# First tiles of a graph network's dense build as two pairs per unit, and counts evicted with the source part outermost

## The chip, the cores and the metric

One core of one Trainium2 chip runs the program. The metric is the device time of one execution in microseconds (us). The kernel before takes 6864.65 us, the median of 3 runs (6863.25 to 6872.1).

## The reference

Four layers of a graph network over the same 200,000 edges between 6,250 nodes of 64 features, each followed by a layer norm of the sum of its input and its output:

```python
edge_index = jnp.stack([src, dst])
batch0 = jnp.zeros((6250,), jnp.int32)
x = _layernorm(x + _L0_gnn_ref(x, src, dst, L0_gnn_W, L0_gnn_b), axis=-1)
x = _layernorm(x + _L1_gnn_ref(x, edge_index, edge_attr_64, L1_gnn_u, batch0, ...), axis=-1)
x = _layernorm(x + _L2_gnn_ref(x, src, dst, edge_weight, L2_gnn_gamma), axis=-1)
x = _layernorm(x + _L3_gnn_ref(x, edge_index, L3_gnn_W, L3_gnn_b, ...), axis=-1)
```

Layers 0 and 3 add up, for every node, the rows of the nodes at the sources of its incoming edges (with weights that depend on degrees alone), layer 2 adds them up with `edge_weight`, and layer 1 puts every edge through a small network. The edges come sorted by `dst`, and low-numbered nodes have many more incoming edges than high-numbered ones.

## The kernel before, in words

So that layers 0, 2 and 3 are plain matrix products, the kernel first builds two dense matrices in HBM: `dense_c`, how many edges run from each source to each destination (bf16), and `dense_w`, the sum of their weights (f32). All that the change touches lies in this build, `build_dense` and what feeds it.

A source node is written as `LO * hi + low` with `LO` = 125 and 50 values of `hi`. Five destinations make a group (1,250 groups), two groups a block (`QUAD` = 2, 625 blocks), four groups a unit (`UNIT` = 4, 313 units). For every group one tile of up to 128 edges is always taken (a first tile, its keys and weights lie ready in `firsts`); a group with more edges takes further ones, two groups at a time. There are 591 of these further pairs, most of them in the early units. The names below are those of the loops: VectorE is DVE, TensorE PE, ScalarE ACT, GpSimd POOL.

For each unit, DVE waits until PE has used up the planes of the unit before the last (`first_used`, two slots), makes one-hot planes of all four tiles in one operation (L930 by L949) and their products with three bf16 parts of the weight in a second one (L935 by L951), and then goes through the further pairs of the unit (`more`): a one-hot and a product operation each, half as large. The first tiles' planes are tile `T` in the profile, and those of the further pairs are `X`. In a plane the tiles lie innermost: element n of tile t stands at `n * tiles + t`, so that neighbours of one tile are 4 elements apart in `T` and 2 apart in `X`, and `keys_view`, which takes every second of them, steps over 8 and 4.

PE does per tile one matmul for the counts (L1647, 250 columns) and six for the weights (L1655, 125 or 126 columns), each with its own load of a 128 x 128 stationary operand: 28 matmuls for the first tiles of a unit, 14 for a further pair. Counts and weights of a group share one PSUM bank; a unit has four of the eight. Before the counts of a block PE waits for `first_hots` and for the copies of the block four before (`block_copied`), and before the first weights for `first_products`.

ACT copies each finished block out of its two banks: the weights (L1418, 504 elements a partition, f32) and the counts (L1419, 500 elements, written as bf16 into `counts_out`, T1 or ACC, which print as `T` and `ACC`). A `counts_out` row has 50 source parts `h` of 250 nodes `d`; L1419 goes through it node by node and writes the 50 source parts of a node innermost, each 250 elements (500 bytes) from the last. After five blocks (a batch, L1410 to L1422) ACT copies the degrees (L1422) and loads the next offsets into registers (L391). SP then issues the batch's store to `dense_w` (L505), and after five batches that of the counts to `dense_c` (L510). DVE and PE load offsets (L391) once in two units.

The planes of the change are laid out by `products_of`, `planes_of` (L43 to L48), `hots_view`, `lows_view`, `keys_view` (L402 to L411) and `firsts` (L211), which ranges() and two ACT copies (L1402, L1403) fill once before the build.

Of the kernel before, what the change touches and what calls it, by code (L numbers as in the profile page):

```python
# [6 lines left out]
P = 128  # L7
# [13 lines left out]
LO = 125  # L21
# [21 lines left out]
def products_of(tiles):  # L43
    return tiles * (3 * LO + P - LO)


def planes_of(tiles):
    return products_of(tiles) + tiles * 3 * WCOLS  # L48


HOTS = QUAD * 3 * LO
PRODUCTS = products_of(QUAD)
PLANES = planes_of(QUAD)
KCOLS = COLS + 2 * QUAD
FIRSTS = UNITS * UNIT
# [58 lines left out]
def gnn_kernel(nc, xT, src, dst, weight, eaT, consts, counts, small, mats, wide, gamma_h, out):  # L114
# [9 lines left out]
    with ctx:  # L124
# [82 lines left out]
        first_planes = T12[:, 9440:9440 + SLOTS * planes_of(UNIT) // 2].bitcast(BF16).rearrange("p (s n) -> p s n", s=SLOTS)  # L207
        more_planes = X_full[:, 0:2 * SLOTS * PLANES // 2].bitcast(BF16).rearrange("p (s n) -> p s n", s=2 * SLOTS)
        iota2 = X_full[:, 3072:3072 + P].bitcast(BF16).rearrange("p (n t) -> p n t", t=QUAD)
        iota4 = X_full[:, 3200:3200 + 2 * P].bitcast(BF16).rearrange("p (n t) -> p n t", t=UNIT)  # L210
        firsts = NORM_full[:, 0:6 * FIRSTS // 2].bitcast(BF16).rearrange("p (k g) -> p k g", k=6)  # L211
# [52 lines left out]
        def slot_of(c):  # L264
# [70 lines left out]
                                 "row_first", "group_first", "group_last", "farno", "starts0", "starts1", "colno", "iota2", "iota4", "iota16", "back_no", "one_no", "group_row",  # L335
# [66 lines left out]
        def hots_view(plane, tiles):  # L402
            return plane[:, 0:2 * LO * tiles].rearrange("p (n t) -> p t n", t=tiles)


        def lows_view(plane, tiles):
            return plane[:, 2 * LO * tiles:products_of(tiles)].rearrange("p (n t) -> p t n", t=tiles)
# [309 lines left out]
        def _(dve):  # L717
# [46 lines left out]
            def ranges():  # L764
# [47 lines left out]
                fin(V.tensor_copy(iota4, iota_f.unsqueeze(2).to_broadcast([P, P, UNIT])))  # L812
# [91 lines left out]

                V.memset(firsts[:, :, GROUPS:FIRSTS], -1.0)
                for q in range(SETS):
                    keys, w = raw[:, q % 2, 0, :], raw[:, q % 2, 1, :]
                    to = firsts[:, :, 0:GROUPS].rearrange("p k (a q) -> p q k a", q=SPAN)[:, q, :, :]
                    step = lambda n: dve.wait_ge(firsts_step, q * 3 + n)
                    dve.wait_ge(firsts_copied, q + 1)  # L910
                    for j in range(2):
                        V.scalar_tensor_tensor(to[:, j, :], keys, -float(KEYS * q + LO * j), group_row, ALU.add, ALU.subtract)
                    if q:
                        step(0)
                    V.tensor_tensor(w_rest, w, to[:, 3, :], ALU.subtract).then_inc(firsts_step, 1)
                    step(1)
                    V.tensor_copy(to[:, 4, :], w_rest).then_inc(firsts_step, 1)
                    step(2)
                    V.tensor_tensor(to[:, 5, :], w_rest, to[:, 4, :], ALU.subtract).then_inc(firsts_step, 1)
# [4 lines left out]
            def build_dense():  # L924
                for tiles, planes in ((UNIT, first_planes), (QUAD, more_planes)):
                    V.memset(planes[:, :, products_of(tiles):planes_of(tiles)].rearrange("p s (k n) -> p s k n", k=3)[:, :, :, tiles * LO:tiles * WCOLS], 1.0)
                    V.memset(planes[:, :, 3 * LO * tiles:products_of(tiles)], 0.0)

                def one_hots(plane, tiles, iota, keys):
                    return V.tensor_tensor(plane[:, 0:3 * LO * tiles].rearrange("p (k n t) -> p k n t", k=3, t=tiles),  # L930
                                           iota[:, 0:LO, :].unsqueeze(1).to_broadcast([P, 3, LO, tiles]),
                                           keys.unsqueeze(2).to_broadcast([P, 3, LO, tiles]), ALU.is_equal)

                def products(plane, tiles, weights):
                    return V.tensor_tensor(plane[:, products_of(tiles):planes_of(tiles)].rearrange("p (k n t) -> p k n t", k=3, t=tiles)[:, :, 0:LO, :],  # L935
                                           plane[:, 2 * LO * tiles:3 * LO * tiles].rearrange("p (n t) -> p n t", t=tiles).unsqueeze(1).to_broadcast([P, 3, LO, tiles]),
                                           weights.unsqueeze(2).to_broadcast([P, 3, LO, tiles]), ALU.mult)

                def more(s, x):
# [3 lines left out]
                    one_hots(more_planes[:, x, :], QUAD, iota2, quad[:, 0:3, :]).then_inc(more_hots, 1)  # L943
                    dve.wait_ge(more_hots, s + 1)
                    products(more_planes[:, x, :], QUAD, quad[:, 3:6, :]).then_inc(more_products, 1)
# [596 lines left out]
        def _(pe):  # L1542
# [102 lines left out]
            def build_dense():  # L1645
# [14 lines left out]
                def more(s, x, bank):  # L1660
                    plane = more_planes[:, x, :]
                    pe.wait_ge(more_hots, s + 1)
                    for t in range(QUAD):
                        counts_of(plane, QUAD, t, bank + t, False)
# [264 lines left out]
```

## Time and profile before

| | |
|---|---|
| median of 3 runs | 6864.65 us (6863.25 to 6872.1) |
| profiled execution | 6866.24 us, its span 6864.5 us |
| granted TensorE clock over the span | 0.758 |
| busy: PE, PE's loads, DVE, ACT, POOL | 4765.2, 3754.0, 2697.2, 2113.9, 1953.9 us |
| chain that ended last, by engine | PE 28%, POOL 18%, ACT 13%, issue 13%, DVE 13%, DMA 10% |
| stretch of the dense build | about 200 to 2714 us |

The shares of the whole span mix stages. After the build come the first layer (to about 3.5 ms), the edge network (to about 5.6 ms), whose gathers make POOL's 18% of the chain, and two sweeps over `dense_w`. The stage of the build is the one to read for this change.

### The profile page before, as it was taken

The page shows a single profiled execution, that of the slowest core. Times are in us where ns is not written, and L with a number is a line of the kernel's source. Part 1 is how long each engine was busy: PE and PEld are TensorE (multiplying, and loading weights), DVE is VectorE, ACT ScalarE, POOL GpSimd, SP SyncE. Part 2 cuts the span into 40 slices and gives each one's busy share as a digit, 9 for nine tenths or more (in the row PEclk, how much of TensorE's full clock was granted, in tenths as well). Part 3 has the DMA queues.
Part 4 walks back from the last instruction along what each step waited for, and adds up shares of the span by engine and source line. Part 5 has one row for each costly group of instructions (what it writes and reads, how often), then busy time and mean ns, then how long its engine had stood idle before and what let it go on. Part 6 is the DMA issues. An engine that isn't in the chain of part 4 may idle for free.

```text
span 6864.5 us, 124436 instructions
## 1 busy us (share of the span) xinstructions
PE 4765.2 (69%) x39288; PEld 3754.0 (55%) x39289; DVE 2697.2 (39%) x4429; ACT 2113.9 (31%) x2050; POOL 1953.9 (28%) x2919
## 2 busy tenths in 40 slices
PE   1788988887656565998946666666666667747475
PEld 0567777776545455998934444444444443323275
DVE  8766666554322222112034444444444430030223
ACT  1135666788888886000011111111111100010100
POOL 2332222211000000000007777777777720000000
PEclk6899999997655656899975555555655569979887
DMA  2012222333334333788953333333333349969675
GB/s 74 8 48 62 70 95 77 103 110 116 112 118 131 116 113 110 311 345 338 389 99 84 78 78 78 78 79 79 80 78 78 78 160 418 404 250 418 247 281 195
DMA packets 443175, 1061.60 MB, mean 155 GB/s; under 512 B 127013, under 2 KB 285543, under 8 KB 414216
## 3 DMA queue, kind: packets, MB, share of 16 engines
q1 hardware_dynamic: 390985, 1003.20, 41.1%
q0 software_dynamic: 52096, 57.38, 4.3%
q8 instruction: 30, 0.49, 0.0%
q14 instruction: 64, 0.52, 0.0%
HBM read 815.58 MB, written 244.81 MB: 154 GB/s over the span
## 4 chain that ended last, share of the span: by engine, by line
PE 28%; POOL 18%; ACT 13%; issue 13%; DVE 13%; DMA 10%; ACTq 2%; DVEq 2%; SPq 1%; POOLq 0%
POOL WORK L694 18%; PE banks L1621 12%; PE banks L1655 9%; DMA T<-dense_w 8%; ACT T L1419 5%; ACT ACC L1419 4%; PE banks L1647 3%; PE banks L1706 2%; ACT WORK L1418 2%; DVE X L930 2%; ACTq L391 2%; DMA WORK<-table,idx 2%; DVE T L930 1%; DVE X L935 1%; DVEq L391 1%
## 5 line engine op out<-in xcount | busy, mean ns | idle before, releaser
L694 POOL DMA_INDIRECT WORK<-table,idx x1568 | 1486.1, 948 | 1349.5 <-DVE idx L1050 872.1
L1655 PE MATMUL banks<-T 128*128 128x125 bf16 (+1 forms) x7500 | 951.5, 299 | 0.0
L1655 PEld LDWEIGHTS banks<-T 128*128 128x128 bf16 x7500 | 899.1, 145 | 77.7 <-DVE T L935 42.9
L1621 PE MATMUL banks<-WORK,T 125*128 125x192 bf16 (+1 forms) x10000 | 837.0, 248 | 59.2 <-DVE WORK L1094 59.2
L1621 PEld LDWEIGHTS banks<-WORK,T 125*128 125x128 bf16 (+1 forms) x10000 | 834.6, 99 | 61.6 <-issue 59.5
L1578 PE MATMUL banks<-T,WORK 128*128 x1568 | 275.5, 294 | 767.3 <-DVE WORK L1006 767.3
L1419 ACT ACTIVATE T<-banks 125x500 bf16<-125x500 f32 x325 | 775.1, 2385 | 0.0
L1647 PE MATMUL banks<-T 128*128 128x250 bf16 x1250 | 363.7, 401 | 536.8 <-ACT T L1419 235.6
L1706 PE MATMUL banks<-T,WORK 125*64 125x391 f32 (+1 forms) x3200 | 574.0, 499 | 230.0 <-DMA T<-dense_w 188.6
L1418 ACT ACTIVATE WORK<-banks 125x504 f32<-125x504 f32 x625 | 498.9, 798 | 737.4 <-PE banks L1655 633.4
L1419 ACT ACTIVATE ACC<-banks 125x500 bf16<-125x500 f32 x300 | 716.2, 2387 | 0.0
L1476 ACT ACTIVATE WORK<-WORK 128x512 bf16<-128x512 f32 x196 | 123.5, 630 | 1811.4 <-DVE WORK L1030 1811.4
L1578 PEld LDWEIGHTS banks<-T,WORK 128*128 128x128 bf16 x1568 | 220.3, 140 | 798.1 <-issue 798.1
L654 POOL TENSOR_TENSOR T<-T 128x6 f32 x1182 | 347.6, 317 | 1074.0 <-DVE X L935 944.9
L930 DVE TENSOR_TENSOR T<-X,NORM 128x1500 bf16<-128x1500 bf16 x313 | 294.9, 942 | 827.3 <-PE banks L1655 681.5
L1655 PE MATMUL banks<-X 128*128 128x125 bf16 x7092 | 560.7, 230 | 52.6 <-DVE X L935 49.8
L1655 PEld LDWEIGHTS banks<-X 128*128 128x128 bf16 x7092 | 493.9, 117 | 152.2 <-DVE X L935 140.6
L1706 PEld LDWEIGHTS banks<-T,WORK 125*64 125x64 f32 x3200 | 252.5, 137 | 550.3 <-issue 432.9
L1028 DVE TENSOR_TENSOR WORK<-banks,WORK 128x512 f32<-128x512 f32 x196 | 135.6, 692 | 1000.0 <-DMA WORK<-table,idx 995.6
L1647 PEld LDWEIGHTS banks<-T 128*128 128x128 bf16 x1250 | 116.0, 122 | 678.7 <-ACT T L1419 304.8
L930 DVE TENSOR_TENSOR X<-X,T 128x750 bf16<-128x750 bf16 x591 | 324.9, 550 | 317.2 <-PE banks L1655 250.0
L1593 PE MATMUL banks<-WORK 128*64 128x128 bf16 x1568 | 442.7, 282 | 0.0
(369 smaller groups left out, 5170.8 us busy)
## 6 DMA issues: line engine op xcount, KB each, us to landing
T<-dense_c SPq DMA_DIRECT2D x200, 1562.5 KB, 8.4
T<-dense_w SPq DMA_DIRECT2D x200, 782.0 KB, 10.3
T<-dense_w SPq DMA_DIRECT2D x200, 780.5 KB, 10.4
dense_w<-WORK SPq DMA_DIRECT2D x125, 1093.8 KB
WORK<-rel_rows SPq DMA_DIRECT2D x197, 256.0 KB, 3.8
WORK<-in_eaT SPq DMA_DIRECT2D x392, 128.0 KB
dense_c<-T SPq DMA_DIRECT2D x13, 3125.0 KB, 14.7
dense_c<-ACC SPq DMA_DIRECT2D x12, 3125.0 KB, 14.8
```

Of the source, the lines that this page charges most:

```text
L391: _, values = nc.values_load_multi_w_load_instructions(of, engines=[eng.engine], min_val=low, max_val=high, skip_runtime_bounds_check_beca ...
L654: last = nc.gpsimd.tensor_tensor(quads[:, ds(slot, 1), :, t].rearrange("p s k -> p (s k)"), lists[:, :, ds(at[t], 1)].rearrange("p k c -> ...
L694: nc.gpsimd.indirect_dma_start(out=g_sb[:, u, c * D:(c + 1) * D], out_offset=None, in_=table, in_offset=bass.IndirectOffsetOnAxis(ap=idx[: ...
L930: return V.tensor_tensor(plane[:, 0:3 * LO * tiles].rearrange("p (k n t) -> p k n t", k=3, t=tiles), iota[:, 0:LO, :].unsqueeze(1).to_broa ...
L1418: C.activation(dense_out[0:LO, b0, 2 * b:2 * b + 2, :], both[:, :, KEYS:KEYS + 2 * WCOLS], ACT.Copy)
L1419: C.activation(counts_out[slot][0:LO, :, d:d + QUAD * GROUP].rearrange("p h (g d) -> p g d h", g=QUAD), both[:, :, 0:KEYS].rearrange("p g ...
L1578: T.matmul(z, lhsT, QW12[:, ds(at * 2, P)], start=c in (0, 2), stop=False, skip_group_check=True)
L1593: last = T.matmul(banks[0:D, v, 0:P], parts[:, v, c, 2 * D:3 * D], hots[:, v, c // 2, :, c % 2], start=False, stop=c == CHUNKS - 1, skip_g ...
L1621: last = T.matmul(banks[0:cols, 2 * u + s, 0:3 * D], a_rows[:, u, h * WAYS + s * LO:h * WAYS + s * LO + cols], x123[:, h, :], start=h == 0 ...
L1647: T.matmul(banks[:, bank, 0:KEYS], lows_view(plane, tiles)[:, t, :], hots_view(plane, tiles)[:, t, :], start=begins, stop=False, skip_grou ...
L1655: last = T.matmul(banks[:, bank, to - low:to + LO + high], keys_view(plane, tiles)[:, t, j, :], plane[:, first - tiles * low:past + tiles ...
L1706: last = [T.matmul(banks[c * D:(c + 1) * D, 4 * h + j, 0:n], lt[:, y, :], aw_sb[0:LO, 4 * y + 2 * h + c, j * PIECE:j * PIECE + n], start=f ...
```

## The change

The four first tiles of a unit become two pairs, and each pair is laid out as a further pair is: tiles innermost by two, so that neighbours of one tile are 2 elements apart (`keys_view`: 4). `firsts` is laid out to match, by pairs, with (tile) innermost. The one-hot operation still makes all four tiles at once; the products are two operations, one for each pair, each of which counts up `first_products`. PE's counts and weights go by pair, and PE waits for `first_products` before each pair's weights. `iota4` is dropped. ACT fills `firsts` with two copies per set instead of one.

The counts' copy goes through source parts outermost: for each of the 50, the ten nodes of two groups, which lie side by side in `counts_out`. It reads PSUM in that order too, from node to node 50 elements (200 bytes) apart. What is written where does not change. Line numbers move by up to 6: the copies are L1424 and L1425 in the changed kernel, DVE's operations L930 and L937, PE's L1653 and L1661.

```diff
-def products_of(tiles):
-    return tiles * (3 * LO + P - LO)
...
 HOTS = QUAD * 3 * LO
...
+WEIGHTS = QUAD * 3 * WCOLS
+
+def products_of(pairs):
+    return pairs * HOTS + QUAD * (P - LO)
...
-        firsts = NORM_full[:, 0:6 * FIRSTS // 2].bitcast(BF16).rearrange("p (k g) -> p k g", k=6)
+        firsts = NORM_full[:, 0:6 * PAIRS * QUAD // 2].bitcast(BF16).rearrange("p (w b k t) -> p w b k t", w=2, k=3, t=QUAD)
+        firsts_at = firsts[:, :, 0:BLOCKS, :, :].rearrange("p w (a b) k t -> p b t w k a", b=BATCH)
...
-        def keys_view(plane, tiles):
-            return plane[:, 0:2 * P * tiles].rearrange("p (m j t) -> p t j m", j=2, t=tiles)
+        def keys_view(plane, h):
+            return plane[:, h * HOTS:h * HOTS + QUAD * 2 * P].rearrange("p (m j t) -> p t j m", j=2, t=QUAD)
...
+                def products(plane, pairs, h, weights):
+                    first = products_of(pairs) + h * WEIGHTS
+                    low = plane[:, h * HOTS + QUAD * 2 * LO:(h + 1) * HOTS].rearrange("p (n t) -> p n t", t=QUAD)
+                    return V.tensor_tensor(plane[:, first:first + WEIGHTS].rearrange("p (k n t) -> p k n t", k=3, t=QUAD)[:, :, 0:LO, :],
+                                           low.unsqueeze(1).to_broadcast([P, 3, LO, QUAD]),
+                                           weights.unsqueeze(2).to_broadcast([P, 3, LO, QUAD]), ALU.mult)
...
                 def unit(u, v, offs):
-                    dve.wait_ge(first_used, u * 2 + 2)
-                    one_hots(first_planes[:, v, :], UNIT, iota4, firsts[:, 0:3, ds(u * UNIT, UNIT)]).then_inc(first_hots, 1)
+                    plane, pairs = first_planes[:, v, :], UNIT // QUAD
+                    dve.wait_ge(first_used, u * pairs + pairs)
+                    one_hots(plane, pairs, firsts[:, 0, ds(u * pairs, pairs), :, :].rearrange("p b k t -> p (b k) t")).then_inc(first_hots, 1)
                     dve.wait_ge(first_hots, u + 1)
-                    products(first_planes[:, v, :], UNIT, firsts[:, 3:6, ds(u * UNIT, UNIT)]).then_inc(first_products, 1)
+                    for h in range(pairs):
+                        products(plane, pairs, h, firsts[:, 1, ds(u * pairs + h, 1), :, :].rearrange("p b k t -> p (b k) t")).then_inc(first_products, 1)
...
-                C.activation(firsts[:, 2:4, 0:GROUPS].rearrange("p k (a q) -> p q k a", q=SPAN)[:, q, :, :], got[:, 1:3, :], ACT.Copy).then_inc(firsts_copied, 1)
+                to = firsts_at[:, q // QUAD, q % QUAD, :, :, :]
+                C.activation(to[:, 0, 2, :], got[:, 1, :], ACT.Copy)
+                C.activation(to[:, 1, 0, :], got[:, 2, :], ACT.Copy).then_inc(firsts_copied, 1)
...
-                    C.activation(counts_out[slot][0:LO, :, d:d + QUAD * GROUP].rearrange("p h (g d) -> p g d h", g=QUAD), both[:, :, 0:KEYS].rearrange("p g (d h) -> p g d h", h=HI), ACT.Copy).then_inc(block_copied, 1)
+                    C.activation(counts_out[slot][0:LO, :, d:d + QUAD * GROUP].rearrange("p h (g d) -> p h g d", g=QUAD), both[:, :, 0:KEYS].rearrange("p g (d h) -> p h g d", h=HI), ACT.Copy).then_inc(block_copied, 1)
...
-                    pe.wait_ge(first_products, u + 1)
                     for h in range(blocks):
-                        for t in range(QUAD * h, QUAD * h + QUAD):
-                            last = weights_of(plane, UNIT, t, UNIT * v + t)
+                        pe.wait_ge(first_products, u * 2 + (h + 1))
+                        for t in range(QUAD):
+                            last = weights_of(plane, UNIT // QUAD, h, t, UNIT * v + QUAD * h + t)
                         last.then_inc(first_used, 1)
```

DVE's order at the head of a unit before (ISA rows set up registers and carry the waits; `T<-X,NORM` is the one-hot operation of the first tiles, `T<-T,NORM` their products):

```order
307 L930 ISA [waits first_used]
308 L930 TENSOR_TENSOR T<-X,NORM 128x1500
309 L950 REGISTER_ALU
310 L935 ISA [waits first_hots]
311 L935 TENSOR_TENSOR T<-T,NORM 128x3x500
312 L952 REGISTER_ALU x2
313 L955 REGISTER_ALU [waits more_used]
314 L955 COMPARE_AND_BRANCH
```

and in the changed kernel:

```order
306 L930 ISA [waits first_used]
307 L930 TENSOR_TENSOR T<-X,NORM 128x1500
308 L953 REGISTER_ALU
309 L937 ISA [waits first_hots]
310 L937 TENSOR_TENSOR T<-T,NORM 128x3x250
311 L937 ISA
312 L937 TENSOR_TENSOR T<-T,NORM 128x3x250
313 L956 REGISTER_ALU x2
314 L959 REGISTER_ALU [waits more_used]
315 L959 COMPARE_AND_BRANCH
```

One product operation of 128 x 1500 has become two of 128 x 750, with one more register instruction between them. PE's and ACT's instructions of the build stand in the same order as before.

## Rows read from the trace of the kernel before

**Rows 1.** Windows over the stage: busy time of each engine, granted clock, DMA share.
```profile
core 0: us, PE busy (x) PEld busy (x) DVE busy (x) ACT busy (x) POOL busy (x), PEclk, DMA share, GB/s
600.00:1000.00 400.00, 361.66 (x3567) 299.01 (x3566) 256.43 (x426) 241.54 (x187) 110.53 (x357) 0.95 0.25 78
1800.00:2700.00 900.00, 546.55 (x3859) 448.93 (x3856) 257.98 (x274) 761.88 (x613) 5.73 (x15) 0.59 0.37 116
```
**Rows 2.** Groups by line and form, 200 to 1508 us: busy, mean ns, idle before.
```profile
L930 DVE TENSOR_TENSOR X<-X,T 128x750 bf16<-128x750 bf16 x565 | 310.6, 550 | 284.5 <-PE banks L1655 234.8 <-issue 26.5 <-POOL T L654 13.6
L930 DVE TENSOR_TENSOR T<-X,NORM 128x1500 bf16<-128x1500 bf16 x130 | 122.4, 941 | 85.8 <-issue 69.8 <-PE banks L1655 14.9
```
**Rows 3.** The same, 1800 to 2600 us.
```profile
L1418 ACT ACTIVATE WORK<-banks 125x504 f32<-125x504 f32 x247 | 216.3, 876 | 114.3 <-PE banks L1655 65.3 <-issue 49.1
L930 DVE TENSOR_TENSOR T<-X,NORM 128x1500 bf16<-128x1500 bf16 x124 | 116.8, 942 | 555.9 <-PE banks L1655 555.9
```
**Rows 4.** Timeline of ACT, one batch: start, duration, idle before in brackets.
```profile
2215.16 0.59 ACT L1418 ACTIVATE WORK<-banks 125x504 f32<-125x504 f32 x1 [0.74 <-PE banks L1655]
2215.65 2.30 ACT L1419 ACTIVATE ACC<-banks 125x500 bf16<-125x500 f32 x1
2217.45 0.92 ACT L1418 ACTIVATE WORK<-banks 125x504 f32<-125x504 f32 x1
...
2226.29 2.35 ACT L1419 ACTIVATE ACC<-banks 125x500 bf16<-125x500 f32 x1
2228.85 0.24 ACT L1422 ACTIVATE NORM<-WORK 125x20 f32 x1 [0.21 <-ACT ACC L1419]
2231.45 0.60 ACT L1418 ACTIVATE WORK<-banks 125x504 f32<-125x504 f32 x1 [2.36 <-PE banks L1655]
```
**Rows 5.** Groups of the whole span: ACT's copies out of PSUM.
```profile
L1419 ACT ACTIVATE T<-banks 125x500 bf16<-125x500 f32 x325 | 775.1, 2385 | 0.0
L1403 ACT ACTIVATE NORM<-banks 128x250 bf16<-128x250 f32 x10 | 12.8, 1281 | 0.0
L1396 ACT ACTIVATE T<-banks 128x384 f32<-128x384 f32 x12 | 7.1, 702 | 5.8 <-PE banks L1727 5.8
L1462 ACT ACTIVATE T<-banks 128x500 f32<-128x500 f32 x12 | 7.1, 588 | 706.0 <-PE banks L1789 706.0
L1402 ACT ACTIVATE WORK<-banks 128x250 f32<-128x250 f32 x10 | 4.1, 414 | 129.9 <-PE banks L1738 114.7 <-DVE NORM L919 15.2
```
**Rows 6.** Groups of the whole span: VectorE out of PSUM.
```profile
L1101 DVE TENSOR_REDUCE NORM<-banks 125x64 f32<-125x192 f32 x150 | 46.7, 353 | 562.4 <-PE banks L1621 562.4
```
**Rows 7.** Timeline of PE: further pairs, then a unit, then a further pair.
```profile
641.31 0.39 PE L1647 MATMUL banks<-X 128*128 128x250 bf16 x2
641.54 0.90 PE L1655 MATMUL banks<-X 128*128 128x125 bf16 x12
642.32 0.40 PE L1647 MATMUL banks<-X 128*128 128x250 bf16 x2
...
648.94 1.06 PE L1647 MATMUL banks<-T 128*128 128x250 bf16 x4 [2.16 <-DVE T L930]
649.95 3.07 PE L1655 MATMUL banks<-T 128*128 128x125 bf16 x24
652.84 0.60 PE L1647 MATMUL banks<-X 128*128 128x250 bf16 x2
653.23 1.46 PE L1655 MATMUL banks<-X 128*128 128x125 bf16 x12
654.49 0.62 PE L1647 MATMUL banks<-X 128*128 128x250 bf16 x2
```
**Rows 8.** Windows inside those, early and late: granted clock third from the end.
```profile
280.90:283.80 2.90, 2.90 (x26) 2.88 (x27) 1.83 (x4) 1.81 (x1) 1.03 (x4) 1.00 0.00 0
...
641.30:642.20 0.90, 0.90 (x16) 0.88 (x15) 0.49 (x1) 0.00 (x0) 0.00 (x0) 1.00 1.00 274
653.20:654.40 1.20, 1.20 (x14) 1.17 (x12) 0.00 (x0) 0.00 (x0) 0.36 (x2) 0.50 0.34 146
2206.40:2209.40 3.00, 3.00 (x26) 2.98 (x25) 0.00 (x0) 3.00 (x3) 0.00 (x0) 0.50 0.00 0
```
**Rows 9.** Timeline of DVE, late part and early part.
```profile
2201.28 0.94 DVE L930 TENSOR_TENSOR T<-X,NORM 128x1500 bf16<-128x1500 bf16 x1 [3.32 <-PE banks L1655]
2202.37 0.94 DVE L935 TENSOR_TENSOR T<-T,NORM 128x1500 bf16<-128x1500 bf16 x1
...
647.87 0.94 DVE L930 TENSOR_TENSOR T<-X,NORM 128x1500 bf16<-128x1500 bf16 x1 [2.06 <-issue]
654.94 0.55 DVE L930 TENSOR_TENSOR X<-X,T 128x750 bf16<-128x750 bf16 x1 [2.67 <-PE banks L1655]
```
**Rows 10.** Windows while stores run: DMA share second from the end.
```profile
2215.00:2218.00 3.00, 0.24 (x2) 0.00 (x0) 1.82 (x2) 2.84 (x3) 0.00 (x0) 0.95 0.99 292
...
2227.00:2230.00 3.00, 1.60 (x12) 1.15 (x11) 1.88 (x2) 1.88 (x2) 0.00 (x0) 0.50 0.35 140
2230.00:2233.00 3.00, 2.18 (x19) 1.92 (x16) 0.68 (x1) 1.54 (x2) 0.00 (x0) 0.61 1.01 295
2233.00:2236.00 3.00, 0.61 (x2) 0.15 (x2) 1.21 (x2) 3.00 (x3) 0.00 (x0) 0.96 0.34 93
```

More of the change, by code:

```diff
@@ L40, with planes_of @@
 TABLE = BATCH + 1 + SPAN
-def products_of(tiles):
-    return tiles * (3 * LO + P - LO)
-def planes_of(tiles):
-    return products_of(tiles) + tiles * 3 * WCOLS
 HOTS = QUAD * 3 * LO
-PRODUCTS = products_of(QUAD)
-PLANES = planes_of(QUAD)
+WEIGHTS = QUAD * 3 * WCOLS
+def products_of(pairs):
+    return pairs * HOTS + QUAD * (P - LO)
+def planes_of(pairs):
+    return products_of(pairs) + pairs * WEIGHTS
 KCOLS = COLS + 2 * QUAD
-FIRSTS = UNITS * UNIT
+PAIRS = UNITS * UNIT // QUAD
 RECORD = 3
@@ L924, in build_dense @@
             def build_dense():
[L925 to L937, printed above, removed]
+                for pairs, planes in ((UNIT // QUAD, first_planes), (1, more_planes)):
+                    V.memset(planes[:, :, products_of(pairs):planes_of(pairs)].rearrange("p s (k n) -> p s k n", n=QUAD * WCOLS)[:, :, :, QUAD * LO:QUAD * WCOLS], 1.0)
+                    V.memset(planes[:, :, pairs * HOTS:products_of(pairs)], 0.0)
@@ L1645, in build_dense, with counts_of, weights_of @@
             def build_dense():
-                def counts_of(plane, tiles, t, bank, begins):
-                    T.matmul(banks[:, bank, 0:KEYS], lows_view(plane, tiles)[:, t, :], hots_view(plane, tiles)[:, t, :], start=begins, stop=False, skip_group_check=True)
-                def weights_of(plane, tiles, t, bank):
+                def counts_of(plane, h, t, bank, begins):
+                    T.matmul(banks[:, bank, 0:KEYS], lows_view(plane, h)[:, t, :], hots_view(plane, h)[:, t, :], start=begins, stop=False, skip_group_check=True)
+                def weights_of(plane, pairs, h, t, bank):
                     for j in range(2):
                         for k in range(3):
-                            first = products_of(tiles) + k * tiles * WCOLS
-                            to, past = KEYS + 1 + j * LO, first + tiles * LO
+                            first = products_of(pairs) + h * WEIGHTS + k * QUAD * WCOLS
+                            to, past = KEYS + 1 + j * LO, first + QUAD * LO
                             low, high = (int(j == 0), int(j == 1)) if k == 2 else (0, 0)
-                            last = T.matmul(banks[:, bank, to - low:to + LO + high], keys_view(plane, tiles)[:, t, j, :],
-                                            plane[:, first - tiles * low:past + tiles * high].rearrange("p (n t) -> p t n", t=tiles)[:, t, :],
+                            last = T.matmul(banks[:, bank, to - low:to + LO + high], keys_view(plane, h)[:, t, j, :],
+                                            plane[:, first - QUAD * low:past + QUAD * high].rearrange("p (n t) -> p t n", t=QUAD)[:, t, :],
                                             start=False, stop=False, skip_group_check=True)
```

44 lines of the change are left out of this document (23 added, 21 removed).

## Prediction

> **What bounds the kernel now.** I read the windows over the build first, since the change touches nothing else. They show two regimes [rows 1]. Early, 600 to 1000 us, PE is busy for 362 of 400 us at a granted clock of 0.95 and ACT for 242. Late, 1800 to 2700 us, ACT is busy for 762 of 900 us, PE for 547, and the clock is 0.59. The groups by line give the pace. From 200 to 1508 us there are 130 units and 565 further pairs, about 10 us a unit [rows 2]. From 1800 to 2600 us there are 124 units and no further pairs: 800 / 124 = 6.45 us a unit, with DVE idle for 556 us waiting for PE [rows 3].
>
> Why 6.45 us stands in ACT's timeline. A batch of five blocks (2.5 units) runs from 2215.16 to 2231.45 us [rows 4]: the copies up to 2228.64 (2226.29 + 2.35), 13.5 us or 2.7 a block, and then 2.8 us for the degree copy, the offsets and the waits before the next copy. The last 2.36 us of it are put down to PE, but PE had finished that block; with the load of the offsets in between, I keep the whole 2.8 us as fixed. 16.3 / 2.5 = 6.5 us: **ACT's copies set the late pace**, and of them L1419, 2.385 us for 500 elements [rows 5]. So each part has its own stretch: the copy pays late (313 - 130 = 183 units from 1508 to 2700 us, 591 - 565 = 26 further pairs among them), the pairs pay early.
>
> **The counts' copy.** L1419 is slow by how it writes. A plain copy of 500 f32 elements takes 0.588 us; L1403 writes 250 bf16 elements 20 bytes apart in 1.281 us, where L1402 writes 250 together in 0.414 [rows 5]. That is (1281 - 414) / 250 = 3.5 ns for each element written away from its neighbour, and (2385 - 588) / 500 = 3.6 ns in L1419. After the change ten elements lie together, so there are 50 jumps instead of 500: 588 + 50 x 3.6 = 768 ns. Bounds: 0.588 us if the jumps cost nothing, 2.385 us if nothing is gained. I take **0.77 us**, since L1396, whose f32 elements land 12 bytes apart, takes only 0.702 us for 384: jumps as such cost ACT little, near the low end [rows 5].
>
> The price that this leaves out is the reading: neighbours of the new order are 200 bytes apart in PSUM. No ACT row reads so. VectorE's L1101 reads 192 elements in steps of 256 bytes in 0.353 us, 1.8 ns an element with all that is fixed [rows 6]. I put the reading at nothing; its bad end is that ACT too takes 1.8 ns for each element where a plain copy takes (588 - 414) / 250 = 0.7: 500 x 1.1 = 0.57 us more, 1.34 us a copy. The Trainium skill, "PSUM — Partial Sum Buffer", Specifications, says that PSUM is kept in 8-byte lines and that non-contiguous patterns slow matmuls; it speaks against this order, and I weigh it as the first rival.
>
> A block then costs ACT 0.49 us (from L1418's start to L1419's, 2215.16 to 2215.65) and 0.77, less some 0.1 of overlap: 1.2 us. A batch: 5 x 1.2 + 2.8 = 8.8 us, **3.5 us a unit**.
>
> **The pairs' layout.** PE's timeline shows what the step between neighbours costs. A further pair, laid out by two, takes 641.31 to 642.32 us, 1.0 us for 14 matmuls. A unit, by four, takes 1.06 us for its 4 counts and 3.07 for its 24 weights [rows 7]. And the 24 weights take the same at either clock: 26 matmuls begin or end in 2.9 us at clock 1.00 (280.9 us) and in 3.0 us at 0.50 (2206.4 us) [rows 8]. What holds them is not the array but the fetch of the operands. In the new layout all steps equal a further pair's, so a unit is two of these: 2.0 us at 2.4 GHz. At 1.2 GHz a further pair takes 652.84 to 654.49 us, 1.65 us [rows 7, 8], and a unit 3.3.
>
> The Trainium skill's "SBUF — State Buffer", Specifications, names 16-byte lines that want two hits each; the stationary operand's step goes from 16 bytes (8 elements) to 8 here, which fits. By the page alone only the weights' loads would gain, the counts keep 1.06 us, a unit takes 2.4 us on PE, and the sum below would lose some 130 x 0.2 = 26 us of it, 6300; by the rows the counts gain too (0.39 us for two).
>
> **The products by pair** add one operation: twice 0.55 us [rows 2] in place of 0.94, so 0.16 us on DVE and one register instruction that hides behind the first. PE can begin the first pair's weights 0.4 us sooner.
>
> **Early stretch.** DVE makes two further pairs ahead and then idles 2.67 us (654.94 us) until PE has done the unit's weights [rows 9]. PE's saving, 4.1 - 2.0 = 2.1 us, shortens that wait, until DVE binds with 1.2 to 1.4 us a further pair and 0.16 us more a unit. Bounds: 0.2 us a unit lost if nothing of PE's saving is seen, 2.1 gained. I take half, **1.0 us**: 130 x 1.0 = 130 us.
>
> **Late stretch.** Three engines come to lie close. ACT 3.5 us a unit. PE 2.0 at full clock. DVE: 1.09 us from the one-hot operation to the products (2201.28 to 2202.37) and 2 x 0.55, so 2.2, and the loop's end, once in two units, with about 2 us idle as at 647.87 us [rows 9], and some 0.4 us of branches elsewhere: (4.4 + 2.0 + 0.4) / 2 = 3.4. So what is late next is DVE's loop end, hardly cheaper than ACT. 183 units x 3.5 us + 26 further pairs x 1.3 = 675 us instead of 1192: **515 us**.
>
> Two things are taken off. Stores: one batch's and one block's run from 2215 to about 2228 us at a DMA share near 1, and the next batch's, alone, about 4 us [rows 10]; five batches at 8.8 us are 44 us, and their stores 13 + 4 x 4 = 29, so DMA does not bind, but the 13 us burst is longer than a batch and holds up the next store; I take 1 us for each of 25 blocks, 25 us. Clock: late PE had 0.59 and early 0.95 [rows 1]; PE will work 2.0 of 3.5 us. If a third of the late units run at 1.2 GHz, where 3.3 us and some 0.7 us of loop give 4.0 us, that is 183 / 3 x 0.5 = 30 us.
>
> Filling `firsts` with 20 copies of 125 elements instead of 10 of 250 costs 10 x 0.2 us at most (the fixed part of a copy, 414 - 250 x 0.83), beside DVE's own writes; dropping `iota4` gives back about half a microsecond. Together nothing. The later stages are the same instructions on the same data in HBM.
>
> **Sum.** 130 + 515 - 25 - 30 = 590 us. The profiled execution took 6866.24 us (its span is 6864.5), 1.6 above the median of 6864.65. 6866.24 - 590 = 6276, 6275 against the median.
>
> **Rivals.**
> 1. *Reading PSUM costs.* At 1.34 us a copy a block takes 1.73: 5 x 1.73 + 2.8 = 11.5 us a batch, 4.6 us a unit, 183 x 1.1 = 200 us less gain: 6475 us. For it: the order of reading is new and no ACT row has it; the skill's lines of PSUM. Against: L1101. Chance 0.14, with all prices between 1.0 and 1.7 us.
> 2. *The clock stays at 1.2 GHz through the late stretch*: 4.0 us a unit throughout, 60 us less than forecast, 6335 us. For it: 0.59 now; against: PE will idle less between bursts. Chance 0.10.
> 3. *PE is not helped* (something else than the step holds `T`): a unit keeps 4.1 us on PE, with the loop 4.5 late, and the early gain is gone: 183 x 1.95 - 25 = 330 us, 6535 us. Against: rows 7 has both layouts side by side at one clock. Chance 0.05.
> 4. *The copy is not helped*: late pace stays 6.45, early 110 to 130 us remain: 6745 us. It would be so if each element paid for leaving its place in PSUM what it pays now in SBUF. Chance 0.03.
> 5. *Slower.* ACT pays 3.6 ns an element for the new reading and twice 50 jumps for the writing: 588 + 1800 + 360 = 2.75 us; 5 x 3.14 + 2.8 = 18.5 us a batch, 7.4 us a unit, 183 x 0.95 = 174 us more. Less the early 130 us that is 6910 us. It decides where the late unit reaches 6.45 + 130 / 183 = 7.16 us, 17.9 us a batch: a copy of (17.9 - 2.8) / 5 - 0.39 = 2.63 us. Chance 0.04.
>
> **How the numbers follow.** The forecast has 0.63 (with a faster end: DVE's loop end at 1.1 us idle and the early gain at 1.4 us give 6160), and 0.01 is left for no change. The range of 8 in 10 takes the forecast, the clock rival and the cheaper half of the reading rival, up to 1.2 us a copy: 6150 to 6425 us. A measurement here tells 0.2%, about 14 us, from no change: faster 0.95, same 0.01, slower 0.04.
>
> **What would show it.** L1425 near 0.77 us (0.6 to 0.9); PE's 12 weights of a pair of `T` in about 0.9 us at clock 1.00; late units 3.4 to 3.7 us apart, with DVE idle little before its one-hot operation; ACT busy for a smaller share of the late stretch; early units about 1 us shorter. The prediction is wrong if the copy stays above 1 us, if the late pace is above 4 us, or if the time from the end of the build to the end of the span, 4150 us now, moves by more than 10 us.

## The result and the profile after

The changed kernel takes 6161.41 us (median of 8 runs, 6156.31 to 6166.76), the kernel before 6869.87 us on the same chips (8 runs, 6863.25 to 6879.89): ratio 0.8969, 95% interval 0.8959 to 0.8978. That is 708 us less where 590 were forecast. The span of the profiled execution is 6157.1 us, its granted clock 0.797.

Windows of the kernel after, over the two stretches that answer to [rows 1]:

```profile
core 0: us, PE busy (x) PEld busy (x) DVE busy (x) ACT busy (x) POOL busy (x), PEclk, DMA share, GB/s
600.00:1000.00 400.00, 340.65 (x4133) 271.25 (x4130) 302.99 (x540) 115.36 (x226) 132.35 (x408) 0.96 0.33 103
1325.00:1990.00 665.00, 467.53 (x5502) 402.12 (x5502) 389.47 (x605) 385.59 (x807) 46.53 (x111) 0.90 0.66 205
```

Early, DVE does 540 operations in 400 us instead of 426. Late, the same stretch of work now takes 665 us; ACT is busy for 58% of it instead of 85%, PE for 70%, and the clock is 0.90 instead of 0.59.

All kernels of this study are read by three marks of their traces: the start of the first unit's one-hot operation, that of unit 130's, and the end of the last counts' copy. "Early" lies between the first two, "late" (183 units) between the last two. Before: 195.8, 1503.6, 2698.0. After: 194.0, 1325.4, 1990.5. Early went from 1307.8 to 1131.3 us (-176.5) and late from 1194.4 to 665.1 (-529.3). From the last copy to the end of the span it is 4166.5 us before and 4166.6 after, so the build accounts for the whole difference. In the other profiles of this study that part, with the same instructions in it, takes 4164 to 4184 us; single runs are therefore compared by the marks rather than by their totals.

Groups of the whole span after, for [rows 5]: the copy of the counts (from both buffers) and that of the weights.

```profile
L1424 ACT ACTIVATE WORK<-banks 125x504 f32<-125x504 f32 x625 | 378.2, 605 | 1101.9 <-PE banks L1661 975.5 <-issue 104.2 <-DMA dense_w<-WORK 21.4
...
L1425 ACT ACTIVATE T<-banks 125x500 bf16<-125x500 f32 x325 | 197.9, 609 | 0.0
L1425 ACT ACTIVATE ACC<-banks 125x500 bf16<-125x500 f32 x300 | 183.2, 611 | 0.0
```

The copy takes 0.61 us, hardly more than the 0.588 of a plain one [rows 5]. The reading (200 bytes between neighbours) and the 50 jumps together cost 0.02 us.

Groups of 200 to 1325 us after, for [rows 2]:

```profile
L930 DVE TENSOR_TENSOR X<-X,T 128x750 bf16<-128x750 bf16 x563 | 309.9, 550 | 84.1 <-issue 25.9 <-POOL T L655 24.8 <-PE banks L1661 17.3
...
L930 DVE TENSOR_TENSOR T<-X,NORM 128x1500 bf16<-128x1500 bf16 x129 | 121.3, 940 | 91.1 <-issue 88.4 <-PE banks L1661 1.5
```

DVE's wait for PE ahead of the further pairs' one-hots went from 234.8 to 17.3 us: PE's saving was taken until DVE itself set the pace; by the records of its queue DVE stands at semaphores for only 31 of the 1131 early us (before: 218 of 1308).

Timelines after, one batch of ACT (for [rows 4]), then PE's late units (for [rows 7]):

```profile
1709.08 0.59 ACT L1424 ACTIVATE WORK<-banks 125x504 f32<-125x504 f32 x1 [5.61 <-DMA dense_w<-WORK]
1709.57 0.59 ACT L1425 ACTIVATE T<-banks 125x500 bf16<-125x500 f32 x1
1710.04 0.59 ACT L1424 ACTIVATE WORK<-banks 125x504 f32<-125x504 f32 x1
...
1713.70 0.58 ACT L1425 ACTIVATE T<-banks 125x500 bf16<-125x500 f32 x1
1714.50 0.24 ACT L1428 ACTIVATE NORM<-WORK 125x20 f32 x1 [0.21 <-ACT T L1425]
```
```profile
1703.01 0.63 PE L1653 MATMUL banks<-T 128*128 128x250 bf16 x4 [1.92 <-ACT T L1425]
1703.48 1.61 PE L1661 MATMUL banks<-T 128*128 128x125 bf16 x24
1704.93 0.62 PE L1653 MATMUL banks<-T 128*128 128x250 bf16 x4
```

A block costs ACT 0.96 us from start to start, a unit costs PE 1.92 (1703.01 to 1704.93). The 5.61 us ahead of 1709.08 are put down to a store, but ACT's own queue shows its load of the offsets from 1703.34 to 1708.76, and the copy starts 0.32 us behind it. So it is for 1534.56 and 1882.69 (5.79 and 5.57 us); in the other two of the five waits for stores, of 2.2 us each, the load takes 1.8 and 1.3. A wait named after one releaser can hide a register load, which no group lists.

Waits of 1325 to 1990 us after, those of ACT, DVE and PE, longest sums first (us, times, longest):

```profile
...
ACT WORK L1424 <- PE banks L1661: 157.4, 93, 8.6
DVE T L930 <- PE banks L1661: 134.0, 64, 4.8
DVE T L930 <- issue: 100.7, 106, 4.0
PEld banks L1653 <- ACT T L1425: 97.8, 61, 5.9
...
PE banks L1653 <- DVE T L930: 78.1, 46, 3.4
```

ACT and DVE wait for PE, and PE for both. These sums count a register load as a wait if another engine's result came while it ran. The records of the engines' own queues tell the two apart. The table gives the late stretch in us; the last column is the time in which an engine could only stand at a semaphore that was still to be counted up, nearly always by another engine or a store.

| late stretch | operations | register loads beside them | other instructions and gaps | waits for semaphores |
|---|---|---|---|---|
| ACT before, of 1194 | 1009 | 134 | 50 | 1 |
| ACT after, of 665 | 386 | 183 | 53 | 44 |
| DVE after, of 665 | 389 | 149 | 100 | 27 |
| PE after, of 665 | 468 | 108 | 43 | 46 |

Before, ACT set the late pace throughout. After, each of the three is taken up by its own work for 619 to 638 of 665 us, and register loads are a large part of it.

### The profile page after: what moved, and what is told of

Read it like the earlier page. It is cut to its first block, busy times and chain, and to the rows that moved or that the text cites. A ratio compares the mean times of both kernels' runs of the same rounds, so it can differ in the third digit from the quotient of the medians.

```text
span 6157.1 us, 125070 instructions
## 1 busy us (share of the span) xinstructions
PE 4274.2 (69%) x39288; PEld 3324.5 (54%) x39289; DVE 2721.4 (44%) x4741; ACT 1043.4 (17%) x2060; POOL 1970.1 (32%) x2919
## 4 chain that ended last, share of the span: by engine, by line
PE 23%; POOL 20%; DVE 19%; issue 14%; DMA 12%; DVEq 6%; ACT 3%; ACTq 2%; SPq 1%; POOLq 1%
POOL WORK L695 20%; PE banks L1627 13%; DMA T<-dense_w 9%; DVE X L930 4%; PE banks L1661 4%; DVE T L930 3%; PE banks L1712 3%; DMA WORK<-table,idx 2%; DVEq L392 2%; ACTq L392 2%; PE banks L1653 1%; DVEq L930 1%; ACT WORK L1424 1%; DVE X L937 1%; DVEq L960 1%
## 5 line engine op out<-in xcount | busy, mean ns | idle before, releaser
L655 POOL TENSOR_TENSOR T<-T 128x6 f32 x1182 | 362.8, 329 | 839.1 <-DVE X L937 695.4
L1661 PE MATMUL banks<-X 128*128 128x125 bf16 x7092 | 548.5, 226 | 63.0 <-DVE X L937 57.8
L1661 PE MATMUL banks<-T 128*128 128x125 bf16 (+1 forms) x7500 | 569.3, 237 | 0.4 <-DVE T L937 0.2
L1661 PEld LDWEIGHTS banks<-X 128*128 128x128 bf16 x7092 | 459.7, 116 | 202.0 <-DVE X L937 193.0
L1424 ACT ACTIVATE WORK<-banks 125x504 f32<-125x504 f32 x625 | 378.2, 605 | 1101.9 <-PE banks L1661 975.5
L1661 PEld LDWEIGHTS banks<-T 128*128 128x128 bf16 x7500 | 531.5, 120 | 50.7 <-DVE T L937 42.9
L1653 PE MATMUL banks<-T 128*128 128x250 bf16 x1250 | 220.2, 296 | 317.1 <-DVE T L930 177.5
L930 DVE TENSOR_TENSOR T<-X,NORM 128x1500 bf16<-128x1500 bf16 x313 | 294.5, 941 | 327.9 <-issue 190.7
L1597 PE MATMUL banks<-WORK 128*128 128x128 bf16 x1568 | 417.8, 266 | 9.8 <-DVE WORK L1048 9.8
L1588 PE MATMUL banks<-W1c,WORK 128*128 128x128 f32 x1568 | 400.2, 437 | 0.0
L930 DVE TENSOR_TENSOR X<-X,T 128x750 bf16<-128x750 bf16 x591 | 325.2, 550 | 93.9 <-issue 34.5
L937 DVE TENSOR_TENSOR X<-X,T 128x750 bf16<-128x750 bf16 x591 | 325.2, 550 | 88.6 <-DVE X L930 2.6
```

The costliest lines, as they stand in the source:

```text
L655: last = nc.gpsimd.tensor_tensor(quads[:, ds(slot, 1), :, t].rearrange("p s k -> p (s k)"), lists[:, :, ds(at[t], 1)].rearrange("p k c -> ...
L930: return V.tensor_tensor(plane[:, 0:pairs * HOTS].rearrange("p (k n t) -> p k n t", n=LO, t=QUAD), iota2[:, 0:LO, :].unsqueeze(1).to_broad ...
L937: return V.tensor_tensor(plane[:, first:first + WEIGHTS].rearrange("p (k n t) -> p k n t", k=3, t=QUAD)[:, :, 0:LO, :], low.unsqueeze(1).t ...
L1424: C.activation(dense_out[0:LO, b0, 2 * b:2 * b + 2, :], both[:, :, KEYS:KEYS + 2 * WCOLS], ACT.Copy)
L1588: last = T.matmul(z_sums[:, v, 2 * c * P:2 * (c + 1) * P].rearrange("p (c h f) -> p h c f", c=2, f=D)[:, 0, :, :], ea_sb[:, v, c * P:(c + ...
L1597: T.matmul(banks[:, v, 0:P], parts[:, v, c, 0:2 * D], hots[:, v, c // 2, :, c % 2], start=c == 0, stop=False, skip_group_check=True)
```

## The experiments

Each ratio is to the kernel before as it ran in the same session (medians of 6866 to 6872 us).

| kernel | us | ratio to before, 95% | early | late |
|---|---|---|---|---|
| before | 6869.87 | | 1307.8 | 1194.4 |
| after | 6161.41 | 0.8969 (0.8959 to 0.8978) | 1131.3 | 665.1 |
| copy only | 6460.96 | 0.9405 (0.9390 to 0.9421) | 1292.1 | 795.8 |
| pairs only | 6700.59 | 0.9750 (0.9734 to 0.9766) | 1155.2 | 1179.6 |
| before, keys as pairs | 6869.57, one run | | 1301.0 | 1187.8 |
| before, products as pairs | 6752.56, one run | | 1191.2 | 1193.6 |
| after, runs of five | 6178.42, one run | | 1128.0 | 688.4 |
| after, begun odd | 6175.68, one run | | 1129.9 | 686.5 |
| after, runs of two | 6172.81, one run | | 1129.8 | 677.1 |
| after, one product | 6182.45 | 0.8992 (0.8977 to 0.9007) | 1149.1 | 670.2 |
| after, four units a loop | 6136.24 | 0.8924 (0.8912 to 0.8936) | 1098.7 | 669.8 |
| the same, offsets for two batches | 6205.37 | 0.9023 (0.9004 to 0.9043) | 1110.4 | 726.6 |
| after, no loads on ACT | 6194.19 | 0.9023 (0.9008 to 0.9038) | 1180.4 | 649.0 |
| four units and no loads | 6122.38 | 0.8907 (0.8895 to 0.8919) | 1118.7 | 632.7 |

**The copy alone.** The kernel before with one line changed:

```diff
-... "p h (g d) -> p g d h", g=QUAD), both... "p g (d h) -> p g d h" ...
+... "p h (g d) -> p h g d", g=QUAD), both... "p g (d h) -> p h g d" ...
```

> Before with the new copy order alone; the planes stay laid out by four. Theory (the parts lean on each other): the copy falls to about 0.6 us, but a unit keeps 4.1 us on PE, whose matmuls stay 119 ns apart, so late units come every 4.4 us or so and the early stretch gains nothing: the build ends 183 x (6.45 - 4.4) = 375 us sooner, 6490 to 6530 us. Rival (the parts simply add, the copy is worth all of the late gain): late units at 3.5 us, 6865 - 530 = 6340 us.

It gains 411 us, nearly all of it late. The copy takes 0.595 us, the matmuls of `T` stay 119 ns apart at both clocks, and PE stands back to back:

```profile
L1419 ACT ACTIVATE T<-banks 125x500 bf16<-125x500 f32 x325 | 193.3, 595 | 0.0
```
```profile
2004.27 1.07 PE L1647 MATMUL banks<-T 128*128 128x250 bf16 x4 [0.82 <-issue]
2005.16 3.04 PE L1655 MATMUL banks<-T 128*128 128x125 bf16 x24
2008.02 1.08 PE L1647 MATMUL banks<-T 128*128 128x250 bf16 x4
2008.92 3.05 PE L1655 MATMUL banks<-T 128*128 128x125 bf16 x24
```

A unit is 3.75 us from start to start (2004.27 to 2008.02), not 4.1: adding the two durations of [rows 7] counted the tail of the counts twice. With loop ends a late unit takes 4.15 us ((795.8 - 28 x 1.3) / 183) for the 4.4 expected, and the early stretch gains 16 us for none expected, so the time lies 30 us below the expected range. The theory stands, the sum of 6340 is far off: PE binds as soon as the copy is short, and waits for the others for only 4 of the 796 late us.

**The pairs alone.** The changed kernel with that line as it was before.

> The changed kernel with the old copy order (single elements ten columns apart); the planes stay in pairs. Theory: the copy is back at about 2.39 us and sets a late pace of 6.4 to 6.5 us a unit, while the early units keep their gain: 6865 - 130 to 180 = 6685 to 6735 us. Rival (parts add, and the pairs help late too): the late pace falls below 6.2 us, under 6660 us.

It gains 171 us, 153 of them early and 15 late, as the theory had it. Its copies set a pace of 6.25 us a late unit:

```profile
L1425 ACT ACTIVATE T<-banks 125x500 bf16<-125x500 f32 x325 | 769.8, 2369 | 0.0
```

(The single elements stand 250 elements, 500 bytes, apart; the "ten columns" of the expectation is a slip.) 411 + 171 = 582, and both together gain 708: 126 us are there only when both are made: the step of a late unit from 4.15 us with the copy alone to the new 3.43.

**Which operand held PE.** The kernel before, with one operand of the first tiles' weights read at the pairs' step:

```diff
-    ... keys_view(plane, tiles)[:, t, j, :],
+    ... keys_view(plane, QUAD)[:, t % QUAD, j, :],
```

> Before, with the stationary operand of the first tiles' weights read as if the plane lay in pairs (a step of 4 elements, 8 bytes, at other places of the same plane); the moving operand keeps its step of 8 bytes. The weights come from other elements, so their values are not the reference's. Theory (the stationary operand's step of 16 bytes holds PE at 119 ns a matmul at either clock): the weights' matmuls stand about 62 ns apart at clock 1.00 and 106 at 0.50, as a further pair's do, and the counts' stay at 224. Rival (the moving operand holds it): 119 ns stays. The copy sets the late pace either way, so the time falls by less than 170 us.

```diff
-    plane[:, first - tiles * low:past + tiles * high].rearrange("p (n t) -> p t n", t=tiles)[:, t, :],
+    plane[:, first - QUAD * low:first + QUAD * LO + QUAD * high].rearrange("p (n t) -> p t n", t=QUAD)[:, t % QUAD, :],
```

> Before, with the moving operand of the first tiles' weights read in steps of 4 elements at other places of the same plane, the stationary operand in steps of 8 as it is. The weights come from other elements, so their values are not the reference's. Theory (the stationary operand holds PE): 119 ns a matmul stays at either clock. Rival (the moving operand's step holds it): 62 ns at clock 1.00 and 106 at 0.50. If both steps must be mended, both runs keep 119.

In the second run the moving operand's step falls from 4 elements (8 bytes) to 2 (4 bytes); the 4 of its expectation is the step before.

The theory fell. PE's timeline with the stationary operand mended, then, in the second fence, with the moving one:

```profile
648.59 2.96 PE L1655 MATMUL banks<-T 128*128 128x125 bf16 x24
```
```profile
643.79 1.06 PE L1647 MATMUL banks<-T 128*128 128x250 bf16 x4
644.79 1.77 PE L1655 MATMUL banks<-T 128*128 128x125 bf16 x24
```

With the stationary step halved the matmuls stand 116 ns apart instead of 119; with the moving step halved (8 bytes to 4) 65 ns at clock 1.00 and 106 at 0.50. The moving operand held PE, some 57 ns of it against 3. It also explains the counts (250 columns: 224 ns apart before, 113 after), whose moving operand made the same step. The second run gains 117 us early, the pairs alone 153; the counts' 0.45 us a unit account for more than the rest.

The Trainium skill's "SBUF — State Buffer", Specifications, has lines of 16 bytes that need two hits each, by which 8 bytes between bf16 elements of the moving operand would be free and 16 bytes of the stationary one dear. The two runs show the reverse.

**What the copy pays for.** The changed kernel with the copy's order varied.

```diff
-    ... "p h (g d) -> p h g d", g=QUAD) ... "p g (d h) -> p h g d"
+    ... "p h (g d) -> p g h d", g=QUAD) ... "p g (d h) -> p g h d"
```

> The changed kernel with the copy writing each group's five nodes side by side (100 runs of five 2-byte elements) in place of ten nodes of two groups (50 runs of ten). Theory 1 (each jump costs 3.6 ns, as the prediction had it, only less than thought at 50): 588 + 100 x 3.6 = 950 ns, against 768 for 50, which came out at 609. Theory 2 (an element pays 3.6 ns only if the 4-byte word it lies in isn't filled by its neighbour; ten fill five words, five leave one half each): 609 + 100 x 3.6 = 0.95 to 0.97 us. Theory 3 (only an element with no neighbour at all pays): 0.60 to 0.62 us. By 1 and 2 a batch takes 1.7 us more of ACT, up to 0.7 us a late unit, 6161 + 60 to 125 us; by 3 the time stays within 15 us of 6161.

```diff
-    counts_out[slot][0:LO, :, d:d + QUAD * GROUP]
+    counts_out[slot][0:LO, :, d + 1:d + 1 + QUAD * GROUP]
```

> The changed kernel with each copy of ten neighbours begun one element (2 bytes) later, so that each run leaves half a 4-byte word at both ends; the counts stand one place off, and the last block's copy is shorter. Theory (words: a half word costs ACT about 4.3 ns of writing, a whole one at most 1.4 for its two elements, and the writing goes on beside the next elements): a run takes 2 x 4.3 + 4 x 0.7 to 1.4 = 11 to 14 ns against 7 for its ten elements, so 50 runs take 0.2 to 0.35 us longer, 0.81 to 0.96 us. Rival (only the number of jumps counts): 50 jumps as before, 0.60 to 0.62 us.

```diff
-    ... "p h (g d) -> p h g d", g=QUAD) ... "p g (d h) -> p h g d"
+    ... "p h (d g) -> p d h g", g=QUAD) ... "p g (d h) -> p d h g"
```

> The changed kernel with the ten nodes of a block ordered so that the copy writes 250 runs of two elements, each a whole aligned 4-byte word; the counts of the nodes stand in another order. Theory (words: only half words are dear): 0.59 to 0.65 us. Rival (jumps: 50 cost 20 ns, 100 cost 185, 500 cost 1797, so 250 lie between): 0.75 to 1.4 us.

The copies of the three, in this order:

```profile
L1425 ACT ACTIVATE T<-banks 125x500 bf16<-125x500 f32 x325 | 251.4, 774 | 0.0
```
```profile
L1432 ACT ACTIVATE T<-banks 125x500 bf16<-125x500 f32 x312 | 229.7, 736 | 0.0
```
```profile
L1425 ACT ACTIVATE T<-banks 125x500 bf16<-125x500 f32 x325 | 217.0, 668 | 0.0
```

250 jumps between whole 4-byte words cost at most (668 - 588) / 250 = 0.3 ns each (the reading there also goes from bank to bank), and 50 jumps that begin inside a word cost 127 ns in all: it isn't the jump that is dear but a 2-byte element that doesn't fill its word. The size of that was wrong in the expectations: a half word costs 1.3 ns (127 / 100) to 1.6 (165 / 100) where whole words lie between, and 3.6 only where every element is alone. Theory 2 of the first run had 0.95 us, the word theory of the second at least 0.81, and the third came 0.02 us above its bound. So the direction is shown, by two runs against the count of jumps; why the price falls among whole words is not. (The run that begins odd also makes one short copy of 50 elements in every 25 blocks.)

The late stretch got 23, 21 and 12 us longer, each in a single run. Late, 366 copies of 164, 127 and 59 ns more make 60, 46 and 22 us, but neighbouring copies overlap: the time that ACT is busy rose by 43, 34 and 17 us. So 0.54 to 0.71 of it came through.

**The products by pair.** One VectorE operation for both pairs instead of two:

```diff
-for h in range(pairs):
-    products(plane, pairs, h, ...).then_inc(first_products, 1)
+V.tensor_tensor(... "p (b k n t) -> p b k n t" ..., ALU.mult).then_inc(first_products, 2)
```

> The changed kernel with the weights' products of both pairs made by one VectorE operation, as before the change, the layout kept. Theory: the split pays little and costs little: one operation of about 0.95 us in place of 0.55 + 0.46 on DVE, 0.06 us a unit saved where DVE binds (some 300 units, 20 us), against PE's first weights 0.4 us later where PE and ACT bind: between 6145 and 6190 us. Rival (the split is what lets PE start early and is most of the late gain): 183 late units lose 0.4 us each, 75 us, 6235 us.

About 20 us slower than the changed kernel, 18 of them early in the profiled run, the slowest of four. The intervals just touch (0.8977 and 0.8978), though each of its four times (6174.88 to 6197.56) lies above all eight of the changed kernel. Early, PE's weight loads now wait 73.8 us for the products (29.1 with the split), and DVE's further pairs wait 71.8 us for PE (17.3). So the split seems worth its second operation, through PE's earlier start, but it is not what makes the late gain.

**Loop ends and loads.** The loops of DVE and PE over four units:

```diff
-with dve.Fori(0, UNITS // 2) as i:
-    offs = offs_of(dve, i * 4, 5)
-    for v in range(2):
-        unit(i * 2 + v, v, offs[2 * v:2 * v + 3])
+with dve.Fori(0, UNITS // 4) as i:
+    offs = offs_of(dve, i * 8, 9)
+    for v in range(4):
+        unit(i * 4 + v, v % 2, offs[2 * v:2 * v + 3])
```

> The changed kernel with the loops of VectorE and TensorE over four units in place of two, so that each loads its offsets half as often. Theory (late, VectorE's loop end stands in the path: 64 to 105 waits put down to issue or PE ahead of its one-hots, up to 4.0 us each): half of some 92 loop ends in the late stretch fall away at 0.7 to 1.5 us each, 30 to 70 us, 6090 to 6130 us. Rival (ACT's copies and its own loads set the late pace, VectorE's loop end hides beside them): within 15 us of 6161.

25 us faster, by neither theory, and in the other place: the early stretch is 33 us shorter, the late one is not (669.8 against 665.1). Early, half of DVE's register loads fall away, but those left are longer (65 of 1.00 us, then 32 of 1.39): 65 us become 45, and another 8 us are saved between DVE's instructions. PE's register loads were halved too, so the run alone doesn't tell which engine sets the early pace; that DVE stands at semaphores for only 31 of 1131 us does. Late, DVE's loads fell from 149 to 109 us and its waits for semaphores rose from 27 to 85: ACT and PE keep the pace when DVE alone gets shorter.

```diff
+if not ahead:
+    ahead.extend(offs_of(act, n * BATCH + 1, (1 + more) * BATCH))
-past = offs_of(act, n * BATCH + 1, BATCH)
+past = [ahead.pop(0) for _ in range(BATCH)]
```

> The same, and ScalarE loads its offsets once in two batches in place of once in one. Theory (ScalarE's load, about 2 us a batch, is on the path late as the prediction had it): 73 late batches, half of them without the load, at 1 to 2 us each: 35 to 70 us below the run before. Rival (its copies wait for PE anyway): within 15 us of the run before.

69 us slower than the run before, by neither theory. ACT's queue holds 37 loads of 6.7 us late (247 us), where the changed kernel has 73 of 2.63 (192 us): a load of ten values costs over twice one of five. And it comes in one piece, while PE can be only two units ahead. The waits of 1330 to 2040 us:

```profile
ACT WORK L1428 <- issue: 228.7, 31, 13.3
...
DVE T L930 <- PE banks L1665: 193.0, 74, 9.6
PEld banks L1657 <- ACT T L1429: 119.6, 45, 12.3
```

In the kernel before, a load's time goes by its place in ACT's unrolled loop of 20 batches. From the records of ACT's queue, batches 21 to 32 before and 101 to 112 after, ns:

```
before 5299 2324 2312 547 2319 2267 2241 543  2238 2237 2252 546
after  5571 2274 2257 546 2332 2259 4980 1295 2216 2345 2311 2041
```

The upper pattern repeats to the end of the build in the kernel before, and early in the changed one (5297, 2305, 2252, 548 for batches 21 to 24). Late in the changed kernel four to six places of twenty rise, as the lower row shows. The mean load of DVE and PE grows there too, from 1.10 to 1.64 and from 0.95 to 1.53 us. What makes them longer is not known.

Last, no loads on ACT at all, since PE counts the blocks that are done:

```diff
-past = offs_of(act, n * BATCH + 1, BATCH)
...
-act.wait_ge(more_used, past[b] + SLOTS)
+act.wait_ge(blocks_done, n * BATCH + (b + 1))
...
+                        pe.wait_ge(more_used, offs[blocks] + SLOTS)
+                    pe.sem_inc(blocks_done, blocks)
```

> The changed kernel without ScalarE's loads of the offsets: TensorE counts the finished units on a semaphore (after a unit with further pairs it first waits for its own last matmul), and ScalarE waits for that count, a constant of its loop. Theory (the loads, 2.6 us a batch in the late stretch of the changed kernel and 190 us of its 661, stand in ScalarE's path about half of the time, as copies made 60 to 165 ns longer lengthened the late units by 0.4 to 0.5 of what ScalarE then took more): 0.4 to 0.5 of 190 us, 75 to 95 us, 6065 to 6085 us, with late units at 3.0 us. Rival 1 (a load's time, 0.55, 2.3 or 5.4 us by its place in the unrolled loop, is that of the code behind it and stays when the load is gone, as a wait put down to issue): within 20 us of 6161. Rival 2 (TensorE or VectorE is next in line at once): 15 to 60 us.

33 us slower than the changed kernel: 49 lost early, 16 won late, where 75 to 95 were expected. Its waits, early (200 to 1374 us), then late (1374 to 2023 us):

```profile
ACT WORK L1423 <- PEq L1695: 895.6, 128, 90.3
...
DVE X L930 <- PE banks L1660: 80.0, 89, 2.8
```
```profile
ACT WORK L1423 <- PEq L1695: 132.3, 67, 6.5
...
ACT WORK L1423 <- DMA dense_w<-WORK: 52.7, 20, 6.6
...
ACT WORK L1423 <- issue: 4.2, 5, 3.0
```

Early, PE's wait for its own last matmul is handed on to DVE, whose wait for PE rises from 17.3 to 80.0 us. Late, the 192 us of loads are gone, and issue with them (86.5 to 4.2 us), so rival 1's wait does not stay behind; but ACT now waits for PE (158 us) and for stores (60 us) instead. Late that is rival 2: DVE, which waits for others for only 21 of 649 us, is next in line at once. The early loss was in none of the three. The 0.4 to 0.5 of the copies did not carry over to loads.

And without loads on ACT, with the loops over four units:

> The same, with the loops of VectorE and TensorE over four units. Theory (VectorE's loop end pays in the early stretch, ScalarE's loads late, so the two add): the run before less 25 to 33 us. Rival (with ScalarE's loads gone VectorE binds late too, so its loop end pays there as well): less 45 to 80 us.

72 us below the run before, inside the rival's 45 to 80, though only in part where the rival had it: by the marks 62 us are early and 16 late, where four units alone gave nothing late. This is the fastest kernel of the study, 6122.38 us, ratio 0.8907 (0.8895 to 0.8919), below the changed kernel's whole interval; with four units alone (0.8912 to 0.8936) its interval overlaps.

## Why the prediction was right, and where it missed

The direction, the two stretches and their engines held: the pairs paid early, the copy late, and what follows the last copy kept its length. The time missed by 114 us and lies inside the range, 11 us from its lower end. The terms missed as follows.

- **The copy** was priced by the jump (50 x 3.6 ns on 0.588) and came at its low bound, 0.61 for 0.77 us. Shown: whole words carry no such price. Rivals 1, 4 and 5 all rested on dear reading or dear jumps and fell with it; reading PSUM 200 bytes apart cost no more than 0.02 us over a plain copy. What the Trainium skill's "PSUM — Partial Sum Buffer", Specifications, says of matmuls does not carry over to ACT's copy here.
- **The late pace**, 3.5 us, came out (late 665 us for 675), and for a reason that held in part. ACT's batch was to take 8.8 us with 6.0 of copies; it takes 9.1 (665 / 73). The copies take 4.8 (5 x 0.96), while the loads grew from 1.97 us a batch (144 us in 73) to 2.63, and 0.6 of waits for others came in. That three engines come to lie close held as well, though not by the 2.0 us a unit that PE was given: its register loads (108 us with no matmul beside them) and matmuls that keep it busy for 468 us, some of them at 1.2 GHz, bring it level with the others. So no one engine sets the pace: adding to ACT's copies costs over half of what is added, halving DVE's loop ends saves nothing, and taking ACT's loads away gives 16 us.
- **PE's unit** at the pairs' rate was right: 62 ns a matmul at 2.4 GHz and 106 at 1.2, 1.92 us a unit for the 2.0 forecast. That the stationary operand's step fitted, as the prediction had it, was wrong: the moving operand did it. The rows that the sum was made from (a further pair beside a unit) didn't need to know which.
- **The early gain**, 1.0 us a unit, was half of a bound of 2.1 for want of a reason; it is 1.36 (176.5 / 130). The bound was itself too high, as 4.1 us for a unit counted the tail of the counts twice: 3.75 - 1.92 = 1.8. DVE's waits for PE fell away nearly whole, and with the pairs alone it is already 1.17.
- **The two deductions**, 25 us for stores and 30 for the clock, were too large. Five waits, 21.4 us, stand under stores, but register loads fill nearly all of them: the queue shows 1.2 us of waiting for stores. In the run without these loads 60 us of it came up. Late, the clock was 0.90, and 18% of the gaps between the weights' matmuls of `T` were at 1.2 GHz (765 of 4197, 100 ns or more), where a third of the units was taken; what that cost was not measured by itself.

Terms by the marks: early 46 us more than forecast, late 14, deductions 55: 115 in all, against 117 by the spans (707.4 for 590).

What stays open: the late 3.43 us (665 us less 28 further pairs at 1.3, over 183) are no one engine's, and no run shortened all three at once. Why the register loads of all three grew late is not known, and the run without loads on ACT changed the release of the banks as well, so it doesn't price the loads alone.

## What to carry to other kernels

Let ScalarE write 2-byte results so that neighbours in its order fill whole 4-byte words; here runs of two already brought a copy from 2.39 to 0.67 us, where runs of ten gave 0.61. Price a stride on TensorE by the moving operand first, and look for both layouts side by side in one trace. When two engines lie close under a third, the gains don't add: 411 and 171 us gave 708 together, and behind it each further engine gave back only tens. Before a wait is put down to the engine that it is named after, look in the waiting engine's own queue for a register load that ran over the same time.

## What the hardware showed that was not expected

- Moving operand in bf16 at 8 bytes a step: 119 ns for 125 columns at either clock, 62 and 106 at 4 bytes. Stationary operand at 16 bytes instead of 8: 3 ns.
- ScalarE reading 500 f32 with neighbours 200 bytes apart in PSUM: 0.609 us against 0.588.
- A lone 2-byte write of ScalarE costs 3.6 ns more than a neighbour's; among whole words 1.3 to 1.6.
- A register load of five values on ACT takes 0.55, 2.3 or 5.4 us by its place in the unrolled loop, and at some places 4 to 5 us late in the changed kernel; ten values take 5.3 to 10 us.
